# Weight loads moved to SyncE, and the last group's sums taken chunk by chunk, in a fused token, scan and FFN block

### Which function is being tuned?

```python
pooled = x.reshape(B, C, n, K, n, K).sum(axis=(3, 5))
h = concat([einsum('bcij,ce->bije', pooled, channel_weights), txt])
# block on layernorm(h)
u, z, dt = split(rms_norm(x, rms1_w) @ W_in)
alpha = exp(-softplus(dt + dt_bias))                 # 12 heads
hs = scan over the rows: hs = alpha * hs + u         # 768 channels
x1 = x + ls1 * (scaled_tanh(hs * silu(z)) @ W_out)
lat, logits = scaled_tanh(rms(x1) @ W_down), rms(x1) @ W_router * 2
w = weights of the two largest logits of 8 experts
out = x1 + ls2 * (einsum('blr,erc,ble->blc', lat, G, w) @ W_up)
h = h + out
# FFN on the signs of layernorm(h), with sign weights
h = h + sf2 * (sign(prelu(sf1 * (sign(norm(h)) @ sign(w1).T) + b1)) @ sign(w2).T) + b2
```

### What was edited?

- `load_weights` (24 DMAs) moves from ScalarE to SyncE, where it stands behind group 0's `tokens_out`; it waits for those four copies (`pT_in`) instead of the last pixels. ScalarE's `load_w_in` waits for the same semaphore instead of group 0's third tile's first quarter, and group 0's `token_high` follows right behind it.
- For group 15 alone, `out_proj`, `mixture` and `ffn_out` become `_late` forms: the outer loop is over chunks, the inner over the five row tiles, each of which has a PSUM bank. DVE then takes all five tiles in one instruction, and group 15's last addition is on DVE instead of GpSimd.
- A few PSUM banks change, and with them the order of many calls on each engine in `head` and `tail`; in `step` a few PE calls change places and waits. The amount of work and of data is otherwise as before.

```diff
-    EMB, OUT, MIX, FFN = (6, 0), (0, 5), (4, 1), (6, 4)
-    LAT, LGT, WTR, SGT = 2, 4, 2, 0
+    EMB, OUT, MIX, FFN = (6, 1), (0, 4), (4, 1), (6, 5)
+    OUT_LATE, MIX_LATE, FFN_LATE = 0, 0, 1
+    LAT, LGT, WTR, SGT = 2, 5, 2, 0
-    U = [[3, 6], [7, 2], [3, 2], [3, 3], [7, 4], [1, 5]]
+    U = [[3, 6], [7, 2], [3, 2], [3, 7], [6, 4], [1, 5]]
-    W1T, W2T, GT, GWM = 2, 2, 4, 4
+    W1T, W2T, GT, GWM = 2, 4, 0, 0
...
             # SyncE
+            def load_weights(st, d, part):
+
+                if st.first(d):
+                    if part == 0:
+                        sp.wait_ge(pT_in, 64)
+                    for dst, src in weight_parts[6 * part:6 * part + 6]:
+                        sp.dma_start(dst, src, allow_slow_non_contiguous=True).then_inc(w_dma, 16)
...
             def head(at):
                 text_in(at[0], 0)
                 tokens_out(at[0], 0)
+                load_weights(at[0], 0, 0)
+                load_weights(at[0], 0, 1)
+                load_weights(at[0], 0, 2)
+                load_weights(at[0], 0, 3)
                 decay_out(at[0], 0)
...
             # ScalarE, load_w_in
-                    act.wait_ge(x_in[XTILES - 1], 16)
+                    act.wait_ge(pT_in, 64)
...
-            def load_weights(st, d, part):    # on ScalarE, waited for x_last[XQ - 2]
...
             def head(at):
                 load_w_in(at[0], 0)
+                token_high(at[0], 0)
                 load(at[1], 0, 0)
                 load(at[1], 0, 1)
                 load(at[2], 0, 0)
                 load(at[1], 0, 2)
-                load_weights(at[0], 0, 0)
                 load(at[2], 0, 1)
                 load(at[2], 0, 2)
-                token_high(at[0], 0)
-                load_weights(at[0], 0, 1)
-                load_weights(at[0], 0, 2)
-                load_weights(at[0], 0, 3)
+                split_high(at[0], 0)
                 high1(at[0], 0)
-                split_high(at[0], 0)
...
             # VectorE, group 15
+            def result_late(st, d):
+
+                if st.has(d):
+                    dve.wait_ge(f2_done, st.count(d, 2))
+                    dve.wait_ge(hb_done, st.count(d))
+                    dve.wait_ge(stored, st.count(d - 1, 80))
+                    tt(ot[:, :, :], ps[0:TT, FFN_LATE:FFN_LATE + NT, 0:D],
+                       sf2r[:, :].unsqueeze(1).broadcast_to([TT, NT, D]), ALU.mult).then_inc(f2e_done, 2)
+                    dve.wait_ge(f2e_done, st.count(d, 2))
+                    tt(ot[:, :, :], ot[:, :, :], hb[:, :, :], ALU.add).then_inc(ot_done, 1)
...
             # TensorE
+            def ffn_out_late(st, d, j):
+
+                if st.has(d):
+                    pe.wait_ge(q_done[j // 2], st.pair(d, j))
+                    for t in range(NT):
+                        i = mm(ps[0:TT, FFN_LATE + t, 0:D], q[:, j, t * TT:(t + 1) * TT], w2s[:, j, :], start=j == 0,
+                               stop=j == FT - 1)
+                    if j == FT - 1:
+                        i.then_inc(f2_done, 2)
...
                 # tail; out_proj_late (six chunks) and mixture_late (four) are built alike
-                ffn_out(at[15], 0, 0)
-                ffn_out(at[15], 0, 1)
-                ffn_out(at[15], 0, 2)
-                ffn_out(at[15], 0, 3)
...
-                ffn_out(at[15], 0, 4)
+                ffn_out_late(at[15], 0, 0)
+                ffn_out_late(at[15], 0, 1)
+                ffn_out_late(at[15], 0, 2)
+                ffn_out_late(at[15], 0, 3)
+                ffn_out_late(at[15], 0, 4)
+                ffn_out_late(at[15], 0, 5)
```

More of the change, by code:

```diff
@@ L955, in split_high @@
                     i.then_inc(win_high, 1)
-            def load_weights(st, d, part):
[L959 to L963, removed]
             def ffn_signs(st, d):
@@ L1805, in head @@
                 ffn_stats(at[0], 0)
+                scan(at[0], 0, 0, 0)
                 pool_rows(at[1], 0, 0)
@@ L1823, in head @@
                 scan(at[0], 0, 3, 0)
-                pool_rows(at[2], 0, 1)
                 scan(at[0], 0, 3, 1)
                 scan(at[0], 0, 4, 0)
+                scan(at[0], 0, 4, 1)
                 normed(at[1], 0)
-                scan(at[0], 0, 4, 1)
                 scan(at[0], 0, 5, 0)
@@ L1873, in head @@
                 scan(at[2], 0, 1, 1)
-                scan(at[2], 0, 2, 0)
                 weigh(at[0], 0, 3)
                 tokens(at[3], 0, 0)
+                scan(at[2], 0, 2, 0)
+                tokens(at[3], 0, 1)
                 scan(at[2], 0, 2, 1)
-                tokens(at[3], 0, 1)
+                stats1(at[3], 0)
                 scan(at[2], 0, 3, 0)
-                stats1(at[3], 0)
                 scan(at[2], 0, 3, 1)
@@ L2034, in tail @@
                 weigh(at[11], 0, 2)
+                weigh(at[11], 0, 3)
                 scan(at[13], 0, 1, 1)
+                tokens(at[14], 0, 0)
                 scan(at[13], 0, 2, 0)
-                weigh(at[11], 0, 3)
-                tokens(at[14], 0, 0)
+                leaky(at[10], 0, 0)
                 tokens(at[14], 0, 1)
@@ L2065, in tail @@
                 attention_out(at[13], 0, 0)
+                scan(at[14], 0, 0, 0)
                 scaled_out(at[10], 0, 0)
-                scan(at[14], 0, 0, 0)
                 attention_out(at[13], 0, 1)
@@ L2110, in tail @@
                 scan(at[15], 0, 0, 1)
-                scan(at[15], 0, 1, 0)
                 weigh(at[13], 0, 0)
                 weigh(at[13], 0, 1)
+                scan(at[15], 0, 1, 0)
                 scan(at[15], 0, 1, 1)
@@ L2306, in out_proj, with out_proj_late, mixture_late @@
                         i.then_inc(wo_done, 1)
+            def out_proj_late(st, d, j):
+                if st.has(d):
+                    pe.wait_ge(y_done[j // 2], st.pair(d, j))
+                    for t in range(NT):
+                        i = mm(ps[0:TT, OUT_LATE + t, 0:D], y[:, j, t * TT:(t + 1) * TT], wout[:, j, :], start=j == 0,
+                               stop=j == CT - 1)
+                    if j == CT - 1:
+                        i.then_inc(wo_done, 2)
+            def mixture_late(st, d, k):
+                if st.has(d):
+                    pe.wait_ge(lw_done[k], st.count(d))
+                    for t in range(NT):
+                        i = mm(ps[0:TT, MIX_LATE + t, 0:D], lw[:, k, t * TT:(t + 1) * TT], gw[:, k, :], start=k == 0,
+                               stop=k == ET - 1)
+                    if k == ET - 1:
+                        i.then_inc(g_done, 2)
+            def ffn_out_late(st, d, j):
+                if st.has(d):
+                    pe.wait_ge(q_done[j // 2], st.pair(d, j))
+                    for t in range(NT):
+                        i = mm(ps[0:TT, FFN_LATE + t, 0:D], q[:, j, t * TT:(t + 1) * TT], w2s[:, j, :], start=j == 0,
+                               stop=j == FT - 1)
+                    if j == FT - 1:
+                        i.then_inc(f2_done, 2)
             def norm2_transposes(st, d):
@@ L2404, in head @@
                 pe.wait_ge(h0_done, at[0].count(0, 2, 1))
-                pe.wait_ge(h0_done, at[0].count(0, 2))
                 norm1_transposes(at[0], 0)
                 dt_rows(at[0], 0)
+                z_tile(at[0], 0, 0)
                 u_tile(at[0], 0, 0, 0)
-                z_tile(at[0], 0, 0)
+                pe.wait_ge(xl_done, at[0].count(0))
+                pe.wait_ge(h0_done, at[0].count(0, 2))
+                g_transposes(at[0], 0)
                 pe.wait_ge(dtt, at[0].count(0))
@@ L2432, in head @@
                 embed(at[1], 0, 3)
+                pe.wait_ge(scan_done[2], at[0].pair(0, 0))
+                u_tile(at[0], 0, 3, 0)
                 pe.wait_ge(silu_done[1], at[0].pair(0, 2))
                 embed(at[1], 0, 4)
+                pe.wait_ge(silu_done[1], at[0].pair(0, 2))
                 pe.wait_ge(h0_done, at[1].count(0, 2))
-                pe.wait_ge(silu_done[1], at[0].pair(0, 2))
+                g_up(at[0], 0)
+                pe.wait_ge(h0_done, at[1].count(0, 2, 1))
+                u_tile(at[0], 0, 3, 1)
@@ L2437, in head @@
+                pe.wait_ge(h0_done, at[1].count(0, 2, 1))
+                u_tile(at[0], 0, 4, 0)
+                pe.wait_ge(gw_ready, 1)
                 z_tile(at[0], 0, 3)
-                pe.wait_ge(h0_done, at[1].count(0, 2, 1))
+                pe.wait_ge(silu_done[0], at[0].pair(0, 1))
+                u_tile(at[0], 0, 4, 1)
+                pe.wait_ge(scan_done[4], at[0].pair(0, 0))
+                pe.wait_ge(scan_done[3], at[0].pair(0, 1))
                 z_tile(at[0], 0, 4)
-                pe.wait_ge(scan_done[2], at[0].pair(0, 0))
@@ L2538, in head @@
                 pe.wait_ge(lgT_done, at[0].count(0))
+                weight_rows(at[0], 0)
+                pe.wait_ge(x1_done, at[1].count(0, 2))
+                pe.wait_ge(lg_done, at[0].count(0))
+                z_tile(at[2], 0, 0)
+                pe.wait_ge(wT_done, at[0].count(0))
                 u_tile(at[2], 0, 0, 0)
```

(105 more changed lines are left out.)

707 lines of the change are left out of this document (337 added, 370 removed).

### Where does the old version spend its time?

The page is one execution under the profiler, slowest core; times in us unless marked ns, Lnnn a source line. Parts: engine busy times, 40 slices in busy tenths (PEclk is TensorE's granted clock), DMA queues, the critical chain, the costliest instruction groups (busy, mean ns, idle before and its releaser), DMA issues.

```text
span 875.3 us, 17060 instructions
## 1 busy us (share of the span) xinstructions
PE 742.7 (85%) x5600; PEld 714.0 (82%) x5600; DVE 652.5 (75%) x1578; ACT 488.4 (56%) x861; POOL 519.9 (59%) x712
## 2 busy tenths in 40 slices
PE   0002685999899999999999999999999999999864
PEld 0002585999899999999999999999999999999653
DVE  5204964777689888888889797979798889675753
ACT  0004334435576757576666666666666666666653
POOL 3142454567547677776858585858685837344443
PEclk9999997999999999999999999999999999999996
DMA  9998896767776869686868778786879431211001
GB/s 246 222 239 159 201 185 143 149 134 156 145 148 148 149 151 179 144 186 143 175 150 174 164 160 169 158 168 153 176 159 182 98 78 59 56 40 27 27 21 38
DMA packets 66713, 123.85 MB, mean 141 GB/s; under 512 B 15824, under 2 KB 29844, under 8 KB 66660
## 3 DMA queue, kind: packets, MB, share of 16 engines
q0 software_dynamic: 17280, 54.20, 37.2%
q1 hardware_dynamic: 37120, 46.45, 18.9%
q10 hardware_dynamic: 12260, 22.54, 9.6%
HBM read 110.45 MB, written 10.08 MB: 138 GB/s over the span
## 4 chain that ended last, share of the span: by engine, by line
PE 65%; DVE 11%; DMA 9%; ACTq 5%; issue 5%; ACT 2%; SPq 2%; POOL 1%; POOLq 0%; DVEq 0%
PE ps L2303 15%; PE ps L2360 12%; PE ps L2197 5%; PE ps L2201 5%; PE ps L2198 5%; PE ps L2200 4%; PE ps L2199 4%; DVE xm L1701 4%; ACTq L963 4%; PE ps L2394 4%; PE ps L2213 3%; DMA xs<-in_x_dram 2%; DMA alpha_scratch<-al 2%; PE ps L2383 2%; PE ps L2384 2%
## 5 line engine op out<-in xcount | busy, mean ns | idle before, releaser
L634 POOL TENSOR_TENSOR hs<-hs,sz 128x548 f32<-128x548 f32 x96 | 135.6, 1438 | 117.5 <-DVE hs L1681 85.3
L2197 PE MATMUL ps<-xh,win_h 128*128 128x274 f32 x416 | 133.9, 322 | 45.9 <-DVE y L1512 30.0
L2303 PE MATMUL ps<-wout,y 128*112 128x192 f32 x960 | 166.8, 326 | 0.0
L1132 ACT ACTIVATE sg<-ps,biasp,sfp 128x560 bf16<-128x560 f32 x192 | 146.7, 816 | 27.7 <-PE ps L2384 27.6
L2303 PEld LDWEIGHTS ps<-wout,y 128*112 128x112 f32 x960 | 153.6, 177 | 0.3
L1681 DVE TENSOR_TENSOR_SCAN hs<-alb,ps 128x274 f32<-128x274 f32 x192 | 132.2, 711 | 27.0 <-DMA alb<-alpha_scratch 13.9
L626 POOL DMA_DIRECT2D xs<-in_x_dram x135 | 116.7, 955 | 59.5 <-DMA xs<-in_x_dram 47.0
L2197 PEld LDWEIGHTS ps<-xh,win_h 128*128 128x128 f32 x416 | 79.7, 192 | 51.7 <-issue 31.6
L2200 PE MATMUL ps<-xh,win_s 128*128 128x274 f32 x416 | 121.7, 293 | 0.0
L2198 PE MATMUL ps<-xl,win_h 128*128 128x274 f32 x416 | 121.6, 292 | 0.0
L2199 PE MATMUL ps<-xh,win_l 128*128 128x274 f32 x416 | 121.4, 292 | 0.0
(11 more groups left out here) (193 smaller groups left out, 1500.0 us busy)
## 6 DMA issues: line engine op xcount, KB each, us to landing
xs<-in_x_dram POOLq DMA_DIRECT2D x135, 392.0 KB, 7.4
alb<-alpha_scratch SPq DMA_DIRECT2D x96, 274.0 KB, 3.9
xs<-in_x_dram ACTq DMA_DIRECT2D x45, 392.0 KB, 3.8
alpha_scratch<-al SPq DMA_DIRECT2D x16, 205.5 KB, 5.1
out_dram<-ot SPq DMA_DIRECT2D x16, 168.0 KB
lat<-lat SPq DMA_DIRECT2D x16, 140.0 KB, 4.4
out_dram<-ot SPq DMA_DIRECT2D x16, 84.0 KB
out_dram<-ot SPq DMA_DIRECT2D x16, 74.2 KB
```

What stands on the lines that cost most here:

```text
L634: tt(hs[j % 2][:, :], hs[j % 2][:, :], sz[j % 2][:, :], ALU.mult).then_inc(gate_done[j // 2], 1)
L1132: i = a(sg[:, j % 3, k, :].rearrange("p (b n) -> p b n", b=2), ps[:, HID[j]:HID[j] + 2, 0:WH], ACT.Sign, scale=sfp[:, k, j:j + 1], bias=bi ...
L2197: mm(dst, w_h[:, m], hi[:, 0, cols], start=True, stop=False)
L2303: i = mm(tile_out(OUT, t), y[:, j, t * TT:(t + 1) * TT], wout[:, j, :], start=j == 0, stop=j == CT - 1)
```

### How fast was the old version?

| | |
|---|---|
| median of 3 runs | 878.98 us |
| the profiled execution | 876.95 us |
| its span | 875.3 us |
| PE busy | 742.7 us (85%) |
| DVE busy | 652.5 us (75%) |
| POOL busy | 519.9 us (59%) |
| ACT busy | 488.4 us (56%) |
| read from and written to HBM | 110.45 and 10.08 MB |
| granted TensorE clock, mean | 0.983 |

### Did it help?

Change in run time: +0.89%.

The changed kernel took 887.09 us (median of 20 runs, 881.53 to 892.31), the kernel before 880.12 us in the same comparison (20 runs, 873.01 to 891.71). The ratio is 1.0089, with a 95% interval of 1.0064 to 1.0114: slower by 0.9%, some 7 us, where 862 us had been forecast.

A forecast was written before the change was run, and what follows sets the result against it. The prediction took TensorE to bound the middle and late weights to delay the start; 12 us from the start plus 5 from the end made 17 us less, 862 us, 8 times in 10 between 850 and 873.

The forecast's parts named there:

- The middle is bound by TensorE: Middle of the kernel: TensorE busy 294 of 300 us, so an earlier start or shorter end should come through nearly whole.
- The last weight lands near 62 us: Start of the kernel: with weights issued earlier and bytes unchanged, the last one lands 20 us earlier than at 83 us.
- 12 us are kept: Start: 12 of the 20 us remain, as pixels of groups 1 to 3 and decays' trips share full DMA engines.
- The end saves 5 us: End of the kernel: chunked last sum, moved last addition and a little more hidden by group 15's mixture and output projection.
- the chunked last sum: End: five matmuls (0.7 us) left behind the last sign instead of thirty (4.1 us), saving 3.4 us.
- the last addition: End: 2.2 us on GpSimd becomes about 1 us on VectorE, 1 us less after the wider multiply.
- the rest hidden: End: group 15's mixture and output projection hide a little more, within the 5 us counted for the end.
- The strongest way to no gain: Start and tail: late pixels cost TensorE its gain, bank waits cost the tail's; 880 us; within 1% was given 0.14.

### Why was the prediction wrong?

The forecast was 17 us less, 12 from the start of the kernel and 5 from its end; neither came. The two profiled executions differ by 15.3 us: 11.0 of them stand when the loop ends, and 4.3 come behind it. The medians differ by only 7 us. If the end costs its 4.3 us in them too, some 3 us are left for the start (an estimate, as the start varies from run to run).

The main cause at the start is that it is set by the pixels and the decays' round trip, and by who waits for which bytes, and not by when the last weight lands. With group 2's pixels held back until group 0's decays had been computed, the changed kernel took 875.5 us (ratio to the kernel before 0.9913) instead of 887.1 us (1.0089). That run changed ScalarE's order and the bytes in flight at once; its first scan came 16.0 us earlier, 12.6 of them by decays that left earlier and 3.5 by a shorter trip. At the end, the new order costs more ahead of the last sum than the chunks save in it.

- The middle is bound by TensorE, so an earlier start comes through. Right: one group takes 45.4 us in both, and what was gained or lost when the loop ended stood unchanged through the whole loop.
- The last weight lands near 62 us, 20 us earlier. Right in time: it was issued at 54.6 us and landed 5.9 us later, and the FFN statistics ended 16.6 us earlier. But the bytes were counted as one stream without a gap, and the change puts a gap in it: W_in and all weights wait for group 0's token copies, and from 20 to 30 us the DMA engines ran at a share of 0.30 where they had 1.07. That is up to 7.7 us of full engines (an estimate from the two shares), lost for whatever comes behind. Every run with the early weights has this gap (shares of 0.30 to 0.37), and none closes it, so its price is open.
- Of that, 12 us are kept. This is the first step that failed, and the larger. The first scan came only 5.7 us earlier, because its other input, the decays, had to make their trip to DRAM and back through full DMA engines: 11.5 + 7.1 us, where the kernel before sent them at a share of 0.46 and 0.69 in 2.2 + 3.8 us. And the decays started late, as ScalarE waited 21.4 us for pixels of group 1 to land before it split W_in. I had counted the pixels of groups 1 to 3 as a discount of a few us behind the first scan, and not as the thing that sets it. The move of the weights alone, with the first calls of ScalarE that go with it and all else as before, took 886.1 us (ratio 1.0086): no byte is saved, and group 1's pixels came so much later that VectorE waited for them to 93.7 us. In that run GpSimd's norm of group 0's rows also stood behind additions of pixels and ran at 57.2 instead of 39.4 us, so it does not show the traffic alone.
- The gain of 5.7 us was then lost to the new order. VectorE pools group 1 behind the first scan instead of ahead of it, so group 1's tokens reached TensorE no earlier than before (102.9 against 102.4 us). With the poolings put back ahead of the scan the kernel took 879.6 us (0.998), about 9.6 us less by the ratios. Group 0's silu behind group 3's load, on the other hand, with a wait of 20.8 us in the table, cost next to nothing (886.0 us with it moved).
- No price was given for the clock. TensorE ran no matmul from 73.7 to 92.1 us; from 80 to 90 us its granted clock stood at 0.50, that is 1.2 GHz of 2.4, and at 0.66 on average from 75 to 100 us. The kernel before is given 1.00 there, but its matmuls of 274 columns followed each other at 0.23 us up to 85 us and at 0.13 us after that, so it too ran at about half speed for its first 3.3 us. Over the whole kernel the same 5600 matmuls kept TensorE busy for 753.9 us instead of 742.7. The Trainium skill says in "TensorE: Matmul & The Clock Gate", under "What's actually happening", that a gate sets this clock by how busy the engine has been; the trace agrees, as the fall to 0.50 lies inside that stretch without a matmul. How much of the loss is the clock I can't say: it was nearly as low (0.73 from 75 to 100 us, 748.2 us busy) in the run that took 875.5 us.
- The end saves 5 us: 3.4 us by the chunked last sum, 1 us by the last addition, the rest hidden. This is the second step that failed. Of the 3.4 us, 0.9 came: the sum's five banks are free only when the fifth of six signs has been taken, so all thirty matmuls ran in one piece behind it, for 5.0 us at a granted clock of 0.50 (4.1 us at 0.63 before), and ended 3.4 us after the last chunk was ready instead of 4.3. The addition moved as expected, 1.2 us on VectorE for 2.2 us on GpSimd. The projection of the last group, which I had counted among the small rest, does overlap: with all three sums taken tile by tile again the kernel took 894.2 us, 9 us more than the changed one. But that only pays for the order that was laid around it. From group 11's residual sum to the end the kernels with the new tail took 250.7 to 253.2 us in five profiled executions, those with the old one 246.5 and 248.7. So the tail as a whole is 2 to 7 us slower, and not 5 us faster. The loss lies ahead of the last group's end: GpSimd began group 14's last addition 232.6 to 235.3 us behind that sum with the new tail, 225.9 and 227.6 with the old one, while from there to the end the new one took 17.2 to 18.2 us and the old one 20.6 and 21.1.

The strongest way to no gain had been named: 880 us, with pixels that arrive late behind the weights and a tail that loses to waits for banks. Its 880 us came nearest, and it was given too small a chance. With the weights moved alone, TensorE's next tokens did wait for late pixels. In the changed kernel the pixels of group 1 had landed when VectorE got to them at 90.0 us; there it was group 0's decays that the pixels held up, earlier than the rival had put it. A wait for banks at the last sum came too.

In the Trainium skill, "DMA: Bandwidth & Descriptors" says under "Issuing engines are not separate DMA queues" that DMAs started by different engines "will ultimately run on the same 16 DMA engines and interleave". The trace agrees: the weights went from ScalarE's queue to SyncE's, and the DMA share stayed at 1.08 (before: 1.10) from 50 to 75 us. The weights came earlier, the pixels and the decays' trip later, and the gap from 20 to 30 us comes on top.

What stays open: what the idle DMA engines from 20 to 30 us cost; how much of the gain with group 2's pixels held back is ScalarE's order and how much the traffic, beyond what one trace says; and which of the many changed places in the tail costs the 2 to 7 us, as none was tried alone. And the head varies from run to run: with the very same head, the changed kernel's profiled execution reached the loop's end 11.0 us later than the kernel before, and that with the sums by tile 1.8 us later. The medians carry the comparisons above; no single trace's head should be read to a few us.

### What carries over to other kernels?

Where the DMA engines are full, moving a transfer forward moves another back, and a new wait in front of the loads can leave the engines idle: look at the DMA share in short stretches, not only in the one that the change is meant for. Ask which bytes the first dependent chain needs, here pixels of group 0, W_in and then the decays' small round trip, and hold back what is wanted later. A load that waits for an earlier load to land, issued by an engine that also computes, holds that computation: three such loads kept one copy waiting for 15 us here. And a sum by chunks over several banks only overlaps if its banks are free before the last chunks are: look for the wait on the bank, and not only at the wait on the data.

### What did the runs show of the hardware that was not expected?

A transfer of 205 KB to DRAM that took 2.2 us at a DMA share of 0.46 took 11.5 us in the changed kernel at a share of 1.05, with additions of pixels of 392 KB each in flight, and 7.6 us with group 2's pixels held back, also at 1.05. Token copies of 3 and 6 KB each took 2.0 us for group 0 of the changed kernel, and 11.9 us for group 1 in the kernel that holds group 2 back and pools group 1 first. On full engines the time of these small transfers had little to do with their size.

The granted clock of the first 100 us is not to be read alone: in the kernel before it is given as 1.00 while matmuls follow each other at 0.23 us from 81.7 to 85.0 us, twice the 0.13 us that the same matmuls take right after.
